# A transformer layer with mixture of experts on one core: late pages' list in three parts, two-operand split, LN2's shifts on VectorE, page 5 earlier, unread products

## The chip, the cores and the metric

The kernel runs on one core of one Trainium2 chip. The time is the device time of one execution in microseconds, lower is better; it is given as the median of several runs. Every engine (TensorE, VectorE, ScalarE, GpSimd and SyncE, which only issues DMAs) runs its own program, in the order written, and waits on semaphores.

## The reference

4 batches of 512 tokens with 128 features, all fp32. The layer adds cross attention to a context of 77 keys (16 heads of 8 features), then a feed-forward network in which each token goes to one of 8 experts, weighted by its gate.

```python
x = x + attention(layernorm(x), ctx)            # softmax(q k^T / sqrt(8)) v, then Wo and bo
n = layernorm(x)
probs = softmax(n @ router_W + router_b)        # 8 experts
e, gate = argmax(probs), max(probs)
x = x + gate * (relu(n @ W1[e] + b1[e]) @ W2[e] + b2[e])   # 128 -> 512 -> 128
```

## The kernel before

Everything is written out by hand: each engine's list of calls at the end of its block is its order of work, and a semaphore stands for each hand-over.

Attention goes batch by batch (b = 0 to 3) with four tiles of 128 tokens each. VectorE takes LN1's moments, GpSimd the inverse root (`scale`, a power) and, for batches 1 to 3, the normalised rows; for batch 0 VectorE does the shift (L1116) and the rows (L1119) itself. TensorE transposes (L703, L715), projects q (L709, L721), and computes scores twice: once per tile to find each head's maximum (`scores_for_max`, L738, reduced by VectorE in `max_tile`, L1167), and once transposed for the exponentials (`scores`, L759). The maxima are split into a high and a low part (`split_max`, L1179 and L1180) so that a product in the fast 32-bit format (L762) can subtract them; `transpose_max` (L745) waits for the split. GpSimd meanwhile builds the block of keys (`k_block`, L389) and x plus bias (`x_plus_bias`, L381). The intermediate results share four PSUM banks `mi`, whose order of users is written in `BANK_JOBS`; `take(job)` waits until the bank's earlier users have been read. Four more banks, `sc`, hold scores and later the pages.

After attention each batch gets its residual (`residual`), LN2's moments (`stats2`), inverse root and shift (`scale2` and `shift2`, on GpSimd), logits, the expert chosen (`choose`), the rank of each token within its expert (`ranks` on TensorE, `find_slots` on VectorE) and the gate (`keep_gates`, from ScalarE's `gate_exp`). Then `send` scatters the rows of four tiles to slots in memory by four indirect DMAs of GpSimd (L420), so that each group of 128 slots, a page, belongs to one expert. Batch 3 is cut into halves along this path. The sends of a batch wait for its slots, gates and normalised rows (`norm2` on GpSimd for batch 0, `norm2_next` on ScalarE for the others).

There are 23 pages. Five (`EARLY`) are sure to be full before batch 3 is known; VectorE lists them in `list_early`, and SyncE loads them as soon as the 12 sends of batches 0 to 2 have landed. The other 18 are listed in `list_late` (L1351 to L1371), after batch 3's slots, and loaded once batch 3 has landed. A page s is transposed (`transpose_page`, L909), copied by VectorE (`keep_page`, L1376), multiplied by the first layer (`up`, L922), passed through the bias and relu in two halves (`relu_low` on ScalarE, L583, `relu_high` on VectorE, L1383), multiplied by the second layer (`down`, L945), and finished by VectorE (`add_bias`, L1391, and `finish`, L1401); GpSimd writes it out by an indirect DMA (L429). ScalarE copies the expert's first-layer weights beforehand (`keep_w1`, L603). Early pages use one set of banks of `sc`; late pages use `sc` for the first layer, two banks of it each, and `mi` for transposes and second layer.

Of the kernel before, what the change touches and what calls it, by code (L numbers as in the profile page):

```python
# [56 lines left out]
def layer(nc, x, pack, pack2, ctx_rows, w1_rows, W2, out):  # L57
# [7 lines left out]
    with ExitStack() as es:  # L65
# [255 lines left out]
        def _(pool):  # L321
# [12 lines left out]
            def scale(which, b, stats_kept, mv):  # L334

                pool.wait_ge(stats_kept, b + which)
# [115 lines left out]
            shift2(0)  # L452
            norm2(0)
            scale2(1)
            shift2(1)
            send(0, (0, 4))
            scale2(2)
            send(1, (4, 5))
            shift2(2)
            send(1, (5, 8))  # L460
            send(2, (8, 11))
            scale2(3)
            shift2(3)
# [14 lines left out]
        def _(act):  # L478
# [180 lines left out]
            norm2_next(3)  # L659
            keep_w1(0)  # L660
            keep_w1(1)
            gate_exp(3)
# [17 lines left out]
        def _(pe):  # L680
# [230 lines left out]
            def up(s):  # L911
# [6 lines left out]
                if s == EARLY:  # L918
# [129 lines left out]
            logits_half(1)  # L1048
            ranks(3)
            transpose_page(0)  # L1050
# [11 lines left out]
            up(4)  # L1062
            down(3)
            down(4)

            transpose_page(EARLY)
            for s in range(EARLY, PAGES):
# [3 lines left out]
                if s > EARLY:  # L1071
                    down(s - 1)
# [3 lines left out]
        def _(dve):  # L1076
# [48 lines left out]

            def stats2(b):
                await_read(dve, "y", b, 0)
                stats(batch_tiles(b), lambda t: rows[:, t, X2:X2 + D], st2, mv2).then_inc(ln2_stats, 1)
# [465 lines left out]
```

## Time and profile before

| | us |
|---|---|
| runs shown | 164.44, 166.44, 167.6 |
| median | 166.44 |
| profiled execution, its time | 164.75 |
| its span, first to last instruction | 162.9 |
| TensorE busy, share of the span | 134.3, 82% |
| VectorE busy | 104.1, 64% |
| ScalarE busy | 77.3, 47% |
| GpSimd busy | 69.4, 43% |
| mean granted clock of TensorE | 0.928 |

The granted clock is given as a share of the full 2.4 GHz; 0.50 is the lower of its two levels, 1.2 GHz. The chain that ended last is followed back from the last instruction: at each step to what released it.

### The profile page before, as it was taken

What the parts mean: (1) busy time and instruction counts of PE and PEld (TensorE: products, weight loads), DVE (VectorE), ACT (ScalarE), POOL (GpSimd) and SP (SyncE); (2) the same over time, 40 slices, a digit from 0 to 9 for tenths busy, and PEclk for the clock granted to TensorE, in tenths of its full rate; (3) what the DMA queues carried; (4) which work ended last, traced back from release to release, by engine and by line L of the source; (5) the groups of instructions that cost most, each with busy time, mean ns of one, the idle gap of its engine ahead of it and who ended that gap; (6) DMA issues with size and microseconds to landing.
All of it is one profiled execution on the core that took longest, in us unless ns stands there. A gap on an engine that the chain in (4) does not pass through costs nothing.

```text
span 162.9 us, 3212 instructions
## 1 busy us (share of the span) xinstructions
PE 134.3 (82%) x999; PEld 100.7 (62%) x999; DVE 104.1 (64%) x389; ACT 77.3 (47%) x147; POOL 69.4 (43%) x104
## 2 busy tenths in 40 slices
PE   0379949899999999999998964279969999999910
PEld 0157736443754457756854764269959999999910
DVE  4693999650857467876666684834638776777710
ACT  3122133656574495267845317034437756767400
POOL 6388994300000000343578483073552544455550
PEclk9999999999999999999999755557999999999996
DMA  5959999999999999800121120512432133342000
GB/s 122 424 200 406 404 404 405 379 346 395 293 329 404 405 406 399 327 13 4 34 97 65 69 97 32 162 67 87 139 102 83 48 85 89 109 99 58 27 0 0
DMA packets 12672, 31.03 MB, mean 190 GB/s; under 512 B 1757, under 2 KB 4832, under 8 KB 12656
## 3 DMA queue, kind: packets, MB, share of 16 engines
q1 hardware_dynamic: 10864, 26.75, 46.3%
q0 software_dynamic: 1504, 3.17, 5.6%
q10 hardware_dynamic: 288, 0.92, 1.4%
q8 instruction: 8, 0.13, 0.4%
q14 instruction: 8, 0.07, 0.1%
HBM read 10.62 MB, written 20.66 MB: 192 GB/s over the span
## 4 chain that ended last, share of the span: by engine, by line
PE 67%; DVE 19%; issue 4%; DMA 3%; ACT 3%; POOL 1%; DVEq 0%; POOLq 0%; ACTq 0%
PE sc L922 14%; PE sc L759 9%; PE mi L945 8%; PE mi L777 7%; PE mi L738 5%; DVE nmax L1167 4%; PE sc L762 3%; PE sc L945 3%; DMA tokens<-in_x 3%; ACT probs L528 3%; PE mi L843 2%; DVE nmax_parts L1179 2%; PE mi L858 2%; PE mi L785 2%; DVE st L1097 1%
## 5 line engine op out<-in xcount | busy, mean ns | idle before, releaser
L1167 DVE TENSOR_REDUCE nmax<-mi 128x4 f32<-128x308 f32 x56 | 23.1, 472 | 18.1 <-PE mi L738 18.0
L429 POOL DMA_INDIRECT out<-out_sb,pg x23 | 22.6, 983 | 24.4 <-DVE out_sb L1401 23.5
L528 ACT ACTIVATE probs<-sc 128x1024 f32<-128x1024 f32 x24 | 23.3, 1021 | 12.4 <-PE sc L762 11.2
L922 PE MATMUL sc<-pgT,w_pg 128*128 128x128 f32 x184 | 26.3, 290 | 1.6 <-DVE hidT L1383 1.0
L922 PEld LDWEIGHTS sc<-pgT,w_pg 128*128 128x128 f32 x184 | 24.0, 203 | 2.4 <-issue 2.3
L583 ACT ACTIVATE hidT<-sc,w_pg 128x128 f32<-128x128 f32 x46 | 14.4, 364 | 23.0 <-PE sc L922 22.9
L1383 DVE TENSOR_SCALAR hidT<-sc,w_pg 128x128 f32<-128x128 f32 x46 | 14.0, 347 | 13.3 <-PE sc L922 13.3
L420 POOL DMA_INDIRECT slots<-rows,slot_no x16 | 15.9, 996 | 14.7 <-DVE rows L1297 8.7
L738 PE MATMUL mi<-k_blk,qT 32*128 32x308 f32 x112 | 21.8, 480 | 0.0
L759 PE MATMUL sc<-qT,k_blk 32*128 32x512 f32 x96 | 20.5, 633 | 1.0 <-ACT probs L528 0.9
L338 POOL TENSOR_SCALAR shift<-mv 128x4 f32<-128x4 f32 x7 | 1.4, 201 | 43.5 <-DVE mv L1101 43.3
L945 PE MATMUL mi<-w_sb,hidT 128*128 x144 | 19.2, 276 | 0.0
L603 ACT ACTIVATE w_pg<-w_sb 128x644 f32 x23 | 16.8, 738 | 2.1 <-DVE y_sb L1391 2.0
L945 PEld LDWEIGHTS mi<-w_sb,hidT 128*128 128x128 f32 x144 | 17.5, 192 | 0.3 <-issue 0.2
L738 PEld LDWEIGHTS mi<-k_blk,qT 32*128 32x128 f32 x112 | 12.1, 199 | 5.9 <-issue 3.2
L762 PE MATMUL sc<-nmaxT,selr 32*128 32x512 f32 x48 | 14.8, 740 | 0.0
L777 PE MATMUL mi<-probs,v_blk 128*32 128x512 f32 x96 | 12.4, 602 | 0.0
L759 PEld LDWEIGHTS sc<-qT,k_blk 32*128 32x128 f32 x96 | 6.9, 183 | 6.9 <-ACT probs L528 6.5
L1391 DVE SCALAR_TENSOR_TENSOR y_sb<-w_pg,pg 128x128 f32<-128x128 f32 x23 | 7.9, 343 | 0.0
L1401 DVE SCALAR_TENSOR_TENSOR out_sb<-mi,pg,y_sb 128x128 f32<-128x128 f32 x18 | 6.3, 351 | 2.2 <-PE mi L945 1.0
L339 POOL TENSOR_TENSOR rstd<-shift,c 128x4 f32<-128x4 f32 x7 | 7.2, 1025 | 0.6
L945 PE MATMUL sc<-w_sb,hidT 128*128 x40 | 6.2, 305 | 0.7 <-DVE out_sb L1401 0.7
(170 smaller groups left out, 221.1 us busy)
## 6 DMA issues: line engine op xcount, KB each, us to landing
slots<-empty SPq DMA_DIRECT2D x32, 516.0 KB, 6.6
pg<-slots SPq DMA_DIRECT2D x23, 129.0 KB, 2.1
w_sb<-in_w_rows SPq DMA_DIRECT2D x1, 2576.0 KB, 12.7
tokens<-in_x SPq DMA_DIRECT2D x3, 256.0 KB, 7.7
ctx_rep<-in_ctx_rows SPq DMA_DIRECT2D x1, 768.0 KB, 7.6
c<-in_pack ACTq DMA_DIRECT2D x1, 640.0 KB, 6.9
out<-out_sb,pg POOLq DMA_INDIRECT x23, 2.5
c<-in_pack SPq DMA_DIRECT2D x1, 351.5 KB, 4.4
```

Source lines behind the costliest of these rows:

```text
L420: pool.indirect_dma_start(slots, bass.IndirectOffsetOnAxis(ap=slot_no[:, t:t + 1], axis=0), rows[:, t, :], None).then_inc(sent[b // 3], 16)
L429: pool.indirect_dma_start(out_rows, bass.IndirectOffsetOnAxis(ap=pg[:, s % PG_BUFS, TOKEN:TOKEN + 1].bitcast(i32), axis=0), out_sb[:, s % ...
L528: nc.scalar.activation(probs[:, c * GROUPS + 2 * h:c * GROUPS + 2 * h + 2, :], sc[:, 2 * h:2 * h + 2, :], ACT.Exp, scale=SCALE).then_inc(e ...
L583: last = nc.scalar.activation(hidT[:, s % 2, c * P:(c + 1) * P], up_low(s)[:, c * P:(c + 1) * P], ACT.Relu, bias=w1_pg[:, s % W1_BUFS, FF ...
L603: nc.scalar.activation(w1_pg[:, s % W1_BUFS, :], w1_sb[:, bass.ds(experts[s] * W1_ROW, W1_ROW)], ACT.Copy).then_inc(w1_kept, 1)
L738: nc.tensor.matmul(m[:, 0:GH * CTX], qT[group(g), b % 2, t * P:(t + 1) * P], keys[group(g), :, 0:CTX], start=True, stop=True).then_inc(sig ...
L759: nc.tensor.matmul(sc[:, g, :], k_blk[group(g), b, c * P:(c + 1) * P], qT[group(g), b % 2, :], start=True, stop=False)
L762: last = nc.tensor.matmul(sc[:, g, :], selr[group(g), c * P:(c + 1) * P], nmaxT[group(g), b % 2, :], start=False, stop=True)
L777: last = nc.tensor.matmul(m[group(g), :], v_blk[:, b, c * GROUPS + g, :], probs[:, c * GROUPS + g, :], start=c != 1, stop=c != 0)
L922: last = nc.tensor.matmul(to[:, c % 2 * P:(c % 2 + 1) * P], w1_pg[:, s % W1_BUFS, c * P:(c + 1) * P], pgT[:, s % 2, :], start=True, stop=True)
L945: last = nc.tensor.matmul(down_at(s), hidT[:, s % 2, c * P:(c + 1) * P], w2_sb[:, bass.ds(experts[s] * (FC * D) + c * D, D)], start=(c == ...
L1167: V.tensor_reduce(nmax[:, t, g, :], m[:, 0:GH * CTX].rearrange("p (h k) -> p h k", k=CTX), AX.X, ALU.max, negate=True).then_inc(signal, 1)
```

## The change

- VectorE's `list_late` becomes `count_late`, `mark_late` and `number_late`. They stand behind page 0's copy, page 0's relu and bias, and page 0's finish, no longer ahead of page 0. `keep_gates(3)` moves from behind page 0's copy to behind `find_slots(3)`; on ScalarE `gate_exp(3)` moves ahead of the first weight copies.
- `split_max` makes the high part by an instruction of two operands, the maximum of `nmax` and itself, in place of a copy.
- LN2's variance plus epsilon (`keep_variance`) and shift (`shift2`) are computed by VectorE; GpSimd keeps the power alone. `shift2(b)` stands behind `centre_logits` or `normalise_most` in VectorE's order.
- Page 5 (`EARLY`): its transpose stands ahead of the second layer of page 3, its weight copy ahead of page 4's relu, and the loop of late pages now also does page 4's second layer and finish. The two pairs of `sc` banks swap, so that the wait for page 4's result moves from page 5's first layer to page 6's.
- TensorE runs products whose result nobody reads: `warm_up` 8, 8, 1 and 1 (512 columns, zeros) around the projections at the start; `stay_warm` 2, 3 and 14 (384 columns) ahead of the last `Y` transposes, of `ranks(2)` and of `ranks(3)`; `stay_warm_for_pages` 8 ahead of page 0.

What each computes is unchanged. The diff, cut to its core:

```diff
         def up_low(s):
-            return sc[:, 0 if s < EARLY else s % 2, 0:2 * P]
+            return sc[:, 0 if s < EARLY else (s - EARLY) % 2 * 2, 0:2 * P]
         def up_high(s):
-            return sc[:, 1 if s < EARLY else 2 + s % 2, 0:2 * P]
+            return sc[:, 1 if s < EARLY else (s - EARLY) % 2 * 2 + 1, 0:2 * P]
...
             def scale2(b):
-                r, s, last = scale(1, b, ln2_stats, mv2)
-                last.then_inc(ln2_scaled, 1)
-            def shift2(b):
-                pool.wait_ge(ln2_scaled, b + 1)
-                r, s = rstd[:, 1, b * TT:(b + 1) * TT], shift[:, 1, b * TT:(b + 1) * TT]
-                set_shift(r, s, b, mv2).then_inc(ln2_shifted, 1)
+                pool.wait_ge(ln2_stats, b + 1)
+                nc.gpsimd.tensor_tensor(rstd[:, 1, b * TT:(b + 1) * TT], shift[:, 1, b * TT:(b + 1) * TT], neg_half,
+                                        ALU.pow).then_inc(ln2_scaled, 1)
...
             norm2_next(3)
+            gate_exp(3)
             keep_w1(0)
             keep_w1(1)
-            gate_exp(3)
...
             relu_low(3)
+            keep_w1(EARLY)
             relu_low(4)
-            keep_w1(EARLY)
             keep_w1(EARLY + 1)
...
+            def stay_warm_for_pages(n):
+                pe.wait_ge(exp_done, PAIRS * CHUNKS * BATCH)
+                for _ in range(n):
+                    nc.tensor.matmul(sc[:, 3, 0:GKP], selr[:, 0:P], selr[:, :], start=True, stop=True)
...
-                if s == EARLY:
+                if s == EARLY + 1:
                     pe.wait_ge(out_kept, EARLY)
...
+            pe.wait_ge(parts_zero, 1)
+            warm_up(8)
             project_k()
+            warm_up(8)
             project_bias()
+            warm_up(1)
             transpose_x_half(0)
+            warm_up(1)
             transpose_x_half(1)
...
+            stay_warm(("Y^T", 3, 0), 2)
             transpose_sums_half("Y", 0)
             transpose_sums_half("Y", 1)
+            stay_warm(("rk", 2, 0), 3)
             ranks(2)
...
+            stay_warm(("rk", 3, 0), 14)
             ranks(3)
+            stay_warm_for_pages(8)
             transpose_page(0)
...
             up(4)
+            transpose_page(EARLY)
             down(3)
-            down(4)
-            transpose_page(EARLY)
             for s in range(EARLY, PAGES):
                 if s + 1 < PAGES:
                     transpose_page(s + 1)
                 up(s)
-                if s > EARLY:
-                    down(s - 1)
+                down(s - 1)
...
+            def keep_variance(b):
+                own = slice(b * TT, (b + 1) * TT)
+                V.tensor_scalar(shift[:, 1, own], mv2[:, own, 1], EPS, 1.0, ALU.add, ALU.mult).then_inc(ln2_stats, 1)
...
+            def shift2(b):
+                own = slice(b * TT, (b + 1) * TT)
+                dve.wait_ge(ln2_scaled, b + 1)
+                V.scalar_tensor_tensor(shift[:, 1, own], mv2[:, own, 0], -1.0, rstd[:, 1, own], ALU.mult,
+                                       ALU.mult).then_inc(ln2_shifted, 1)
...
-                link(V.tensor_copy(hi, nmax[:, :, :, :]))
+                link(V.tensor_tensor(hi, nmax[:, :, :, :], nmax[:, :, :, :], ALU.max))
...
             choose(3)
             find_slots(3)
-            list_late()
+            keep_gates(3)
             keep_page(0)
-            keep_gates(3)
+            jumped = count_late()
             keep_page(1)
             relu_high(0)
             add_bias(0)
+            counted = mark_late(jumped)
             keep_page(2)
             relu_high(1)
             add_bias(1)
             finish(0)
+            number_late(counted)
             keep_page(3)
...
             finish(2)
+            keep_page(EARLY)
             relu_high(4)
             add_bias(4)
             finish(3)
-            finish(4)
-            keep_page(EARLY)
```

## Rows read from the trace of the kernel before

**Rows 1.** Chain that ended last, whole run: start, us, engine and line.
```profile
51.12 0.86 PE mi L721 x2
...
75.41 0.23 PE sc L762 x4
...
122.23 0.89 PE sc L922 x8
...
147.06 0.89 PE sc L922 x8
```

**Rows 2.** The same chain, 0 to 30 us.
```profile
11.61 1.84 PE mi L709 x4
13.45 1.33 PE mi L738 x4
...
14.81 4.12 DVE nmax L1167 x11
...
21.49 2.85 DVE nmax_parts L1179
...
24.64 0.66 PE mi L745 x4
```

**Rows 3.** Single lines of VectorE: ns least/median/most, first and last start.
```profile
L1179 DVE CAST nmax_parts<-nmax x4: 195/196/2919, 21.4 to 64.4; 128x64 fp32r<-128x64 f32 x4
...
L1116 DVE SCALAR_TENSOR_TENSOR shift<-mv,rstd x2: 147/262/377, 8.2 to 10.1; 128x2 f32<-128x2 f32 x2
...
L1259 DVE TENSOR_TENSOR mean_part<-col_sum,mv x4: 191/192/216, 70.0 to 97.7; 128x32 f32<-128x32 f32 x4
```

**Rows 4.** Order of time, 0 to 27 us: start, us in all, instructions.
```profile
5.15 1.40 PE L697 MATMUL mi<-c 128*128 128x308 f32 x2 [5.15 <-DMA c<-in_pack]
...
8.11 0.50 POOL L395 CAST selr<-c 128x384 fp32r<-128x384 f32 x1
...
18.01 2.50 POOL L381 TENSOR_TENSOR tokens<-tokens,bo 128x512 f32<-128x512 f32 x2
...
21.73 0.60 PE L715 MATMUL mi<-c,xn 128*128 128x128 f32 x4
21.78 2.49 POOL L381 TENSOR_TENSOR tokens<-tokens,bo 128x512 f32<-128x512 f32 x2
```

**Rows 5.** Windows 92, 112, 115 us: busy per engine, granted clock, DMA share.
```profile
92.00:93.00 1.00, 1.00 (x6) 1.00 (x6) 0.42 (x1) 0.00 (x0) 0.50 (x1) 0.50 0.00 0
...
112.00:113.00 1.00, 1.00 (x10) 1.00 (x9) 0.49 (x2) 0.04 (x1) 0.00 (x0) 0.90 0.00 0
...
115.00:120.00 5.00, 4.28 (x36) 3.93 (x36) 2.44 (x8) 2.60 (x6) 2.32 (x3) 1.00 0.37 111
```

**Rows 6.** Chain, 84 to 125 us.
```profile
91.41 1.83 PE mi L812 x8
...
102.42 0.30 DVE cmp_any L1351
...
105.76 1.74 PE sc L922 x8
...
116.36 1.14 PE sc L922 x8
```

**Rows 7.** Order of time, 76 to 125 us; in brackets idle time before.
```profile
96.39 1.06 POOL L339 TENSOR_TENSOR rstd<-shift,c 128x4 f32<-128x4 f32 x1
...
98.17 1.09 POOL L420 DMA_INDIRECT slots<-rows,slot_no  x1 [0.17 <-issue]
...
99.99 0.64 PE L875 MATMUL mi<-one_hot,c 128*128 128x32 f32 x2 [3.52 <-DVE upto L1290]
...
103.22 0.45 PE L909 MATMUL sc<-c,pg 128*128 128x128 f32 x1 [1.35 <-DMA pg<-slots]
...
106.27 0.96 POOL L420 DMA_INDIRECT slots<-rows,slot_no  x1 [7.00 <-DVE rows L1297]
```

**Rows 8.** GpSimd alone in order of time, 5 to 80 us.
```profile
69.49 1.77 POOL L375 TENSOR_SCALAR rows<-rows,rstd,shift 128x128 f32<-128x128 f32 x4
```

More of the change, by code:

```diff
@@ L334, in scale @@
             def scale(which, b, stats_kept, mv):
-                pool.wait_ge(stats_kept, b + which)
+                pool.wait_ge(stats_kept, b)
                 r, s = rstd[:, which, b * TT:(b + 1) * TT], shift[:, which, b * TT:(b + 1) * TT]
@@ L451, in _ @@
             scale2(0)
-            shift2(0)
             norm2(0)
             scale2(1)
-            shift2(1)
             send(0, (0, 4))
             scale2(2)
-            send(1, (4, 5))
-            shift2(2)
-            send(1, (5, 8))
+            send(1, (4, 8))
             send(2, (8, 11))
             scale2(3)
-            shift2(3)
             send(2, (11, 12))
@@ L1124, in stats1 @@
                 stats(batch_tiles(b), lambda t: x_in[:, t, :], st1, mv1).then_inc(ln1_stats, 1)
+            def keep_variance(b):
+                own = slice(b * TT, (b + 1) * TT)
+                V.tensor_scalar(shift[:, 1, own], mv2[:, own, 1], EPS, 1.0, ALU.add, ALU.mult).then_inc(ln2_stats, 1)
             def stats2(b):
                 await_read(dve, "y", b, 0)
[L1128 removed]
+                link(stats(batch_tiles(b), lambda t: rows[:, t, X2:X2 + D], st2, mv2))
+                keep_variance(b)
             def stats2_half(h):
@@ L1132, in stats2_half @@
                 tiles = batch_tiles(LAST)[half_tiles(h)]
-                last = stats(tiles, lambda t: rows[:, t, X2:X2 + D], st2, mv2)
+                moments = stats(tiles, lambda t: rows[:, t, X2:X2 + D], st2, mv2)
                 if h:
-                    last.then_inc(ln2_stats, 1)
-                else:
-                    note(last)
+                    link(moments)
+                    keep_variance(LAST)
+                else:
+                    note(moments)
+            def shift2(b):
[3 more added lines that the diff above has]
+                                       ALU.mult).then_inc(ln2_shifted, 1)
             def keep_values(b):
@@ L1345, in prepare_last, with count_late @@
                 link(V.tensor_scalar(leap[:, :], leap[:, :], float(HOME), None, ALU.add))
-            def list_late():
-                late = PAGES - EARLY
+            late = PAGES - EARLY
+            def count_late():
                 dve.wait_ge(seeded, BATCH)
@@ L1354, in list_late, with mark_late, number_late @@
                 link(V.tensor_tensor(rest[:, :], begun[:, :], done[:, 0:EXPERTS], ALU.subtract))
[L1355 to L1358 removed]
+                note(V.tensor_tensor_scan(rest_end[:, :], ones[:, 0:EXPERTS], rest[:, :], 0.0, ALU.mult, ALU.add))
+                return note(V.tensor_tensor(jump[:, :], leap[:, :], rest[:, :], ALU.subtract))
+            def mark_late(jumped):
+                need(jumped)
+                link(V.tensor_tensor(past_late[:, :, :], rest_end[:, :].unsqueeze(1).to_broadcast([P, late, EXPERTS]),
                                      page_no[:, 0:late].unsqueeze(2).to_broadcast([P, late, EXPERTS]), ALU.is_le))
[L1360 to L1362 removed]
+                note(V.tensor_tensor(jumps_late[:, :, :], past_late[:, :, :],
+                                     jump[:, :].unsqueeze(1).to_broadcast([P, late, EXPERTS]), ALU.mult))
                 with nc.allow_low_precision("counts are whole numbers below 9"):
[L1364 to L1365 removed]
+                    return note(V.reduce_sum(owner_late[:, :], past_late[:, :, :], AX.X))
+            def number_late(counted):
+                need(counted)
                 moved = note(V.reduce_sum(moved_late[:, :], jumps_late[:, :, :], AX.X))
[L1367 removed]
                 V.tensor_scalar(page_exi[:, EARLY:PAGES], owner_late[:, :], EXPERTS - 1, None, ALU.bitwise_and).then_inc(late_kept, 1)
```

17 lines of the change are left out of this document (5 added, 12 removed).

## The prediction

> **What bounds the kernel now.** I read the chain that ended last first, then the table of windows with the granted clock, then the order of time around each place that the diff touches.
>
> From 122 us on the chain is nothing but TensorE: 18 late pages, each a block of 0.89 us for the first layer, one of 0.89 us for the second and a transpose of 0.11 us [rows 1]. Between 122.23 and 147.06 us 13 pages pass, 1.91 us each [rows 1]; nothing of that stretch is edited, and its 40.7 us (122.2 to 162.9) stay. The change can win only ahead of 122.23 us, and there are four places.
>
> The first is the start. The four projection products of 256 columns took 1.84 us, 0.46 each, where products of 512 columns later took 0.43 each [rows 1, 2]: TensorE was at its lower level (1.2 GHz) here, whatever the granted clock prints for these first microseconds. The first score products behind them took 1.33 us, and VectorE's reductions, which then bind, could begin only at 14.81 us [rows 2].
>
> The second is the split of the maxima. Its cast took 2.85 us of the chain [rows 2]; the same line's other three runs took 0.196 us [rows 3]. While it ran, GpSimd worked without a break, from 18.01 us to 24.27 us (six instructions, first and last pair shown), and the cast ended 0.06 us behind the last of them [rows 4]. So it was held by GpSimd, not by its own work. Between 24.6 and 91 us TensorE is the chain with short pieces of others, so what is won ahead of it is handed on; the output homes are written long before anyone needs them.
>
> The third is 91 to 112 us. The granted clock is 0.50 from 92 us and comes back in the window 112 to 113 [rows 5]. The chain goes there through TensorE (the output projection of the last batch 1.83 us, page 0's first layer 1.74 us at the low level, against 0.89 us for such a block later) and through VectorE: the late pages' list, begun at 102.42 us, stands before page 0's copy until 104.97 us [rows 1, 6]. Page 0 had been there since 103.22 us [rows 7].
>
> The fourth is the change from early to late pages: page 4's first layer begins at 116.36 us, page 6's at 122.23 us, 5.87 us for what is 3.8 us in the steady stretch [rows 1, 6].
>
> **The change part by part.**
>
> *Products at the start.* Eight products of 512 columns begin once VectorE has cleared the operand (1.4 us). Nothing in the trace shows such products back to back on the whole array; the nearest is the quartet of the same kind on four row groups, 0.23 us at the full level [rows 1]. I take 0.23 us each, 0.46 at the lower, so eight end at 5.1 us, as the first operands land (5.15 us) [rows 4]. The next eight lie under the wait for the second constants at the full level; at the lower one they would hold the bias product and the first transposes by up to 1 us, once. What is won at the full level: 0.9 us of the 1.84, 0.7 of the 1.33, 0.3 of the two transposes and their copies: 1.9 us, so the reductions begin near 12.9 us. Bounds: nothing, and 2.2. The sixteen reductions behind are VectorE's own 6.6 us and only move.
>
> *The split with two operands.* It now comes at about 19.5 us, in the middle of GpSimd's run. Is a two-operand instruction held too? For it: the only two-operand instruction that met a long GpSimd instruction, LN1's shift at 8.25 us, took 0.377 us against 0.147 us for its twin, and ended with GpSimd's cast (8.61 us) [rows 3, 4]. Against it: LN2's mean product of batch 0, of two operands too, began at 70.0 us inside GpSimd's normalisation (69.49 to 71.26 us) and took at most 0.216 us, where its least is 0.191 us [rows 3, 8]. So either it isn't held, and then TensorE is next: its transposes of batch 2, ended at 22.33 us [rows 4], end at 20.4; or high and low part each wait for the GpSimd instruction under way, and the transposes of the maxima begin near 21.3 us. In place of 24.64 us [rows 2] that is 4.2 or 3.3 us for both places together; I take 3.7. If it is held to the end of the run as the cast was, both places are worth nothing: the rival below.
>
> The Trainium skill, "SBUF — State Buffer", Who interferes with whom, says that a VectorE instruction with two SBUF inputs contends with a GpSimd instruction that reads SBUF, and that the later one fully blocks. By that rule the edit changes which lock is wanted and not that one is wanted. The 0.377 us agrees, the 0.216 us hardly.
>
> *LN2's shifts.* VectorE gets a variance instruction and a shift for each batch, GpSimd loses three of its four. On VectorE's part of the chain are batch 2's shift, batch 3's variance and its shift, each about 0.2 us by their neighbours of 128x4 to 128x32 [rows 3]: +0.6. GpSimd's path to the last send of batch 2 gets shorter: its power took 96.39 to 97.45 us and the send went out at 98.17 [rows 7]; without one instruction before it and two behind, but with gates 0.2 us later, the send goes out near 97.6. Batch 0's normalisation comes about 1 us later, under 7 us of slack before its sends.
>
> *Unread products at 88 to 103 us.* At 384/512 of 0.23 us, 0.17 us each, 0.35 at the lower level. The 2 and 3 lie in gaps of 0.5 us. The 14 are 2.4 us in the gap of 3.52 us before the last ranks [rows 7]; at the lower level 4.9 us, 1.4 too long. The 8 for the pages are 1.4 us, about the gap between the ranks and page 0; at the lower level 1.2 too long. If they hold the clock, the projection gives 0.8 us and the ranks (99.99 us to the slots just ahead of 102.42) 0.85 us [rows 6, 7].
>
> *What is late next at page 0.* VectorE: -0.8 for the projection, +0.6 for LN2, -0.85 for the ranks, then the gates: free near 101.7 us. But page 0 comes 5.05 us behind its last send (98.17 to 103.22 us) [rows 7], now 102.6. So DMA is late next, and of all that only 2.3 us arrive: page 0's first layer begins near 103.4 in place of 105.76 us [rows 6]. Part one of the list no longer stands in front of it.
>
> *Early pages.* Three blocks at the low level (pages 0 and 1 and page 0's second layer; the first, 1.74 us, is shown) become 0.89 each: 2.6 us [rows 6]. The list's 2.55 us (102.42 to 104.97) are now spread; VectorE was busy 2.44 us of 5 there [rows 5], and laid out by hand beside blocks of 0.89 us they cost 0.1 us. Uncovered they would cost 2.55; they can't win anything themselves. Page 5: its sends start once the gates are kept, which moves from 106.27 us [rows 7] to about 102.4, so they land near 109 and page 5 is in at 111.5, just when TensorE has ended page 4's first layer. The step from page 4 to page 6 is then four blocks of 0.89, two transposes and one wait of 0.45 us for page 4's result (it moved from page 5 to 6): 4.3 in place of 5.87, -1.6. Together -4.1. ScalarE copies page 5's weights before page 4's low half; that has 1.2 us of room.
>
> **Sum.** -3.7 - 2.3 - 4.1 = -10.1 us. Waits stay between 96 and 102 us, so I give back 0.6 us for a clock that falls once and late: -9.5. The profiled execution took 164.75 us (span 162.9 and 1.85 around it): 155.25. It lies 1.7 us below the median 166.44; as part of that spread may be the clock's, which the change steadies, I add half, 0.75: **156.0 us**.
>
> **Rivals.**
>
> *The split is held as before* (18%). GpSimd's run ends at 24.27 us whatever comes earlier, so the 3.7 us of start and split go: 159.7 us. For it: the cast began at 21.49 us and waited across two boundaries between GpSimd's instructions; against it: it needed a way to write as well. The Trainium skill's rule above gives this time, if the lock isn't let go at such a boundary.
>
> *The clock falls anyway* (15%), because waits and very small products still fill 88 to 102 us. Then ranks end 1.4 us later than before, the eight products add 2.8 us, page 0 begins 0.7 us late, the three blocks stay slow, and only start, split and page 5 count: -3.7 + 0.7 - 1.6 = -4.6, 160.9 us. Against it: the products themselves fill 95 to 101 us and in the trace the level came back at 112 us behind 3 us without a wait [rows 5].
>
> *Slower: the products don't stream* (2%). If a product on the whole array costs what a full-precision one of 512 columns costs (0.86 us at the full level [rows 1]), the 22 are 14.3 us in gaps of about 4.8 us: +9.5 us before page 0; and the sixteen at the start, 13.8 us from 1.4 us on, hold the first transposes by 5.8 us: about 170 us. Before page 0 alone it eats all gains from 0.68 us for 384 columns on. Against it: the quartet's 0.23 us.
>
> *All as forecast* (62%), within 153.4 and 158. The rest (3%) is for page 5's transpose standing in TensorE's queue ahead of page 3's second layer: each microsecond that page 5 is later than 111.5 us costs one.
>
> Range 153.4 to 160.8: low without the 0.6 and 0.75, with the split free and the start at 2.2; high with either of the first two rivals. What a measurement of this kernel tells from no change is about 2% (3.3 us): faster 0.96, same 0.02, slower 0.02.
>
> **What would show it.** The projection products near 0.22 us per 256 columns and the first reduction before 13 us; the split's first line at 0.2 us or up to 1.3, and its transposes at 20.4 to 21.3 us, or at 24.6 if I am wrong; granted clock at 1.00 from 91 to 102 us; page 0's transposes released by DMA, not VectorE; no 1.5 us hole before page 5; a tail of 40.7 us from page 6. The prediction is wrong if the split still takes 2 us or more, if ranks or page 0 wait for unread products, or if page 5's load is what TensorE waits for.

## The result and the profile after

The changed kernel takes 163.72 us (median of 20 runs, 160.42 to 165.05); the kernel before, beside it, 166.07 us (20 runs, 164.37 to 168.22). The ratio is 0.9751 with a 95% interval of 0.9712 to 0.979: faster, by 2.35 us between the medians and 4.1 us by the ratio, of 10.4 that were forecast. The ratios here and below are made from the runs within 1.5% of their kernel's fastest (7 of the changed kernel's 20), and so can differ from the ratio of the medians (here 0.986); where the two say different things, both are given. The profiled execution took 162.22 us, span 160.4, mean granted clock 0.971; before it was 164.75, 162.9 and 0.928. The forecast for it was 155.25 us, so 7.0 us are to be found.

The chain of the kernel after, 11 to 29 us (start, us, engine and line). Line numbers have moved: the reductions are L1182, the split L1194 and L1195, the transposes of the maxima L741.

```profile
11.33 0.46 PE mi L705 x2
11.80 0.70 PE mi L705 x2
12.50 0.73 PE mi L734 x4
13.25 4.12 DVE nmax L1182 x11
...
19.93 4.39 DVE nmax_parts L1194
24.35 0.23 DVE nmax_parts L1195
24.63 1.06 PE mi L741 x4
25.68 1.56 PE mi L734 x7
...
28.93 1.03 ACT probs L519
```

The start did what it should: projection and first score products are shorter, and VectorE's reductions begin at 13.25 us in place of 14.81 [rows 2]. Then the high part of the split takes 4.39 us of the chain, more than the 2.85 before [rows 2], and the transposes of the maxima begin at 24.63 us, where they began at 24.64. Both places together are worth nothing. The order of time of the same stretch shows what it waits beside:

```profile
1.44 3.78 PE L675 MATMUL sc<-nmax_parts 128*128 128x512 f32 x8 [1.44 <-DVE nmax_parts L1424]
...
17.98 2.50 POOL L377 TENSOR_TENSOR tokens<-tokens,bo 128x512 f32<-128x512 f32 x2
...
19.85 4.46 DVE L1194 TENSOR_TENSOR nmax_parts<-nmax 128x64 fp32r<-128x64 f32 x1
...
20.43 1.36 POOL L385 TENSOR_TENSOR k_blk<-kT,c 128x308 f32<-128x308 f32 x2
...
21.75 2.48 POOL L377 TENSOR_TENSOR tokens<-tokens,bo 128x512 f32<-128x512 f32 x2
...
24.63 1.06 PE L741 MATMUL mi<-c,nmax_parts 128*128 128x128 f32 x4 [3.86 <-DVE nmax_parts L1195]
```

GpSimd's instructions follow each other without a break from 17.98 to 24.23 us, and the high part ends (24.31) just behind the last of them. TensorE had nothing to do for 3.86 us, and that had a second price, in the windows (busy per engine, then granted clock, DMA share and GB/s):

```profile
23.00:24.00 1.00, 0.00 (x0) 0.00 (x0) 1.00 (x1) 0.00 (x0) 1.00 (x2) 1.00 1.04 409
24.00:25.00 1.00, 0.37 (x2) 0.38 (x3) 0.96 (x5) 0.00 (x0) 0.23 (x1) 0.87 1.02 405
25.00:26.00 1.00, 1.00 (x7) 0.67 (x8) 0.97 (x7) 0.28 (x1) 0.00 (x0) 0.50 1.03 409
...
97.00:102.00 5.00, 2.71 (x20) 2.60 (x19) 3.41 (x24) 2.83 (x7) 2.28 (x3) 1.00 0.15 53
102.00:106.00 4.00, 3.21 (x19) 2.51 (x18) 2.28 (x13) 0.46 (x2) 1.92 (x2) 1.00 0.72 198
106.00:107.00 1.00, 0.32 (x2) 0.28 (x2) 1.00 (x4) 1.00 (x3) 0.79 (x1) 0.83 0.39 142
107.00:108.00 1.00, 1.00 (x6) 1.00 (x7) 0.73 (x4) 0.10 (x1) 0.70 (x2) 0.50 0.28 103
```

Behind the idle stretch the granted clock is 0.50 from 25 us (1.2 GHz), so the transposes take 1.06 us in place of 0.66 [rows 2] and the first exponential begins at 28.93 us, 1.25 later than before (27.68). In the late part the clock now holds from 91 to 106 us, where it was 0.50 from 92 to 112 [rows 5], and then falls once, in front of page 1's first layer. The chain, 98 to 123 us:

```profile
98.46 2.98 DMA slots<-rows,slot_no
...
102.16 2.28 DMA pg<-slots
...
104.86 0.96 PE sc L918 x8
...
106.75 2.04 PE sc L918 x8
108.80 1.56 PE sc L941 x8
...
114.35 1.13 PE sc L918 x8
...
117.85 0.61 DVE hidT L1403 x2
...
118.74 0.36 DVE out_sb L1421
...
119.24 1.13 PE sc L918 x8
...
120.53 1.15 PE mi L941 x8
```

The landmarks against before: page 0's first layer at 104.86 (before 105.76), page 4's at 114.35 (116.36), page 6's at 119.24 (122.23) [rows 1, 6], the end at 160.4 (162.9). So the 2.5 us of the span come as +1.3 up to 91 us (the last output projection begins at 92.72, before at 91.41 [rows 6]), -2.2 up to page 0, -1.1 up to page 4, -1.0 up to page 6, and +0.5 in the tail, which is 41.2 us against 40.7. Page 0's first layer stands behind page 1's transpose in TensorE's order, and the transposes of both wait for their page's load:

```profile
103.78 0.30 PE L905 MATMUL sc<-c,pg 128*128 128x128 f32 x1 [0.32 <-DMA pg<-slots]
...
104.55 0.30 PE L905 MATMUL sc<-c,pg 128*128 128x128 f32 x1 [0.47 <-DMA pg<-slots]
```

SyncE, which issues the page loads, has a row of its own in the view of waits (waited for, us in total, times, longest), 100 to 120 us:

```profile
SPq L230 <- DVE page_adr L1391: 7.4, 1, 7.4
```

`page_adr` is the last product of the list's third part, begun at 111.27 us and ended at 111.45. Page 5's load, the first that reads an address from the list, goes out only 1.07 us later, at 112.52, and its transpose runs at 115.31.

### The profile page after: what moved, and what is told of

Read it like the earlier page. It is cut to its first block, busy times and chain, and to the rows that moved or that the text cites. A ratio compares the mean times of both kernels' runs of the same rounds, so it can differ in the third digit from the quotient of the medians.

```text
span 160.4 us, 3298 instructions
## 1 busy us (share of the span) xinstructions
PE 140.9 (88%) x1044; PEld 105.5 (66%) x1044; DVE 106.4 (66%) x397; ACT 77.4 (48%) x147; POOL 66.8 (42%) x92
## 4 chain that ended last, share of the span: by engine, by line
PE 68%; DVE 12%; DMA 7%; issue 4%; POOL 3%; ACT 3%; SPq 1%; DVEq 0%; POOLq 0%; ACTq 0%
PE sc L918 14%; PE sc L755 9%; PE mi L941 9%; PE mi L773 7%; PE mi L734 5%; DVE nmax L1182 4%; DMA tokens<-in_x 4%; PE sc L758 3%; DVE nmax_parts L1194 3%; PE sc L941 3%; ACT probs L519 3%; PE mi L839 2%; DMA slots<-rows,slot_no 2%; POOL slots L416 2%; PE mi L854 2%
## 5 line engine op out<-in xcount | busy, mean ns | idle before, releaser
L1182 DVE TENSOR_REDUCE nmax<-mi 128x4 f32<-128x308 f32 x56 | 23.0, 470 | 17.7 <-PE mi L734 17.7
L425 POOL DMA_INDIRECT out<-out_sb,pg x23 | 22.5, 979 | 24.5 <-DVE out_sb L1421 24.2
L918 PE MATMUL sc<-pgT,w_pg 128*128 128x128 f32 x184 | 25.6, 284 | 1.2 <-DVE hidT L1403 0.7
L918 PEld LDWEIGHTS sc<-pgT,w_pg 128*128 128x128 f32 x184 | 23.1, 197 | 1.9 <-issue 1.2
L755 PE MATMUL sc<-qT,k_blk 32*128 32x512 f32 x96 | 21.1, 656 | 1.2 <-ACT probs L519 1.1
L365 POOL TENSOR_TENSOR rstd<-shift,c 128x4 f32<-128x4 f32 x4 | 4.1, 1028 | 41.6 <-DVE shift L1131 41.6
L734 PEld LDWEIGHTS mi<-k_blk,qT 32*128 32x128 f32 x112 | 11.6, 192 | 5.7 <-issue 3.2
L755 PEld LDWEIGHTS sc<-qT,k_blk 32*128 32x128 f32 x96 | 7.4, 193 | 7.3 <-ACT probs L519 6.8
L675 PE MATMUL sc<-nmax_parts 128*128 128x512 f32 x18 | 7.8, 580 | 1.4 <-DVE nmax_parts L1424 1.4
L675 PEld LDWEIGHTS sc<-nmax_parts 128*128 128x128 f32 x18 | 5.0, 283 | 2.8 <-DVE nmax_parts L1424 1.4
```

The lines of the kernel that those rows point to most:

```text
L425: pool.indirect_dma_start(out_rows, bass.IndirectOffsetOnAxis(ap=pg[:, s % PG_BUFS, TOKEN:TOKEN + 1].bitcast(i32), axis=0), out_sb[:, s % ...
L734: nc.tensor.matmul(m[:, 0:GH * CTX], qT[group(g), b % 2, t * P:(t + 1) * P], keys[group(g), :, 0:CTX], start=True, stop=True).then_inc(sig ...
L755: nc.tensor.matmul(sc[:, g, :], k_blk[group(g), b, c * P:(c + 1) * P], qT[group(g), b % 2, :], start=True, stop=False)
L918: last = nc.tensor.matmul(to[:, c % 2 * P:(c % 2 + 1) * P], w1_pg[:, s % W1_BUFS, c * P:(c + 1) * P], pgT[:, s % 2, :], start=True, stop=True)
L1182: V.tensor_reduce(nmax[:, t, g, :], m[:, 0:GH * CTX].rearrange("p (h k) -> p h k", k=CTX), AX.X, ALU.max, negate=True).then_inc(signal, 1)
```

## The experiments

Times are medians of 6 runs beside 11 runs of the kernel before on the same chip (165.87 to 166.0 us); the range follows in brackets.

**What lets the split go.** Theory: it is held by GpSimd's run of back-to-back instructions, whatever its form. Rivals: it is the form with two operands; or it is each single instruction of GpSimd.

The changed kernel with the plain copy again:

```diff
-                link(V.tensor_tensor(hi, nmax[:, :, :, :], nmax[:, :, :, :], ALU.max))
+                link(V.tensor_copy(hi, nmax[:, :, :, :]))
```

> The changed kernel with one line as it was: the high part by a copy of one operand. Theory 1 (both forms are held until GpSimd first has a gap): nothing changes, the split's first line still takes 4.4 us (19.9 to 24.3 us) and the time is that of the changed kernel, 163.7 us, within 0.6. Theory 2 (the two-operand form made it worse, as it was held 4.4 us where the copy was held 2.9): the copy ends sooner, by up to 1.5 us, and the time is near 162.

163.2 us (161.21 to 164.53), ratio 0.975 [0.9686, 0.9813]. VectorE in order of time:

```profile
19.69 4.55 DVE L1194 CAST nmax_parts<-nmax 128x64 fp32r<-128x64 f32 x1
```

The copy waits just as long, and the ratio is that of the change as made (0.9751). The new form neither helps nor harms.

The changed kernel with GpSimd's work for later batches behind the split:

```diff
             value_ones()
-            x_plus_bias(0)
-            x_plus_bias(1)
-            k_block(2)
-            k_block(3)
-            x_plus_bias(2)
-            x_plus_bias(3)
             scale1(3)
             norm1(3)
+            pool.wait_ge(nmax_split, 2)
+            k_block(2)
+            k_block(3)
+            x_plus_bias(0)
+            x_plus_bias(1)
+            x_plus_bias(2)
+            x_plus_bias(3)
```

> The changed kernel with GpSimd's two key blocks and four x plus bias moved behind the second split, so that GpSimd has nothing to do during the first. Theory 1 (the split is held by GpSimd's instructions): the high part takes 0.2 us, the transposes of the maxima begin at 20.6 us in place of 24.6, the clock doesn't fall at 24 us (1.2 us more), and the time is 163.7 - 5.2 = 158.5 us. Theory 3 (it is held by something else, a wait that the profile doesn't show): still 4 us, 163.7 us.

158.12 us (155.35 to 160.18), ratio 0.944 [0.9378, 0.9503]: 5.6 us less than the change as made in the median, 5.2 by the ratio. The high part in this kernel:

```profile
21.45 0.21 DVE L1195 TENSOR_TENSOR nmax_parts<-nmax 128x64 fp32r<-128x64 f32 x1
```

The transposes of the maxima begin at 22.37 us in this profile, not at the expected 20.6. It is of the slowest of the six runs, and its start was slow too: the projections took 1.74 us, at the lower level in spite of the products ahead of them. In the profile of the same order of GpSimd further below (third part early) they took 1.17 us, and the transposes begin at 20.69.

The changed kernel with one gap in GpSimd's run, and all its work where it was:

```diff
+            pool.wait_ge(nmax_split, 1)
             k_block(2)
```

> The changed kernel with one added wait: GpSimd waits for the first split between x plus bias of batch 1 (ends 20.5 us) and key block 2. Theory 1: the high part is let in at the gap, 20.5 us, takes 0.7 us from 19.85, the transposes begin near 20.9 us, and the time is about 0.3 us above that of the kernel with all of it moved. If a held instruction is let in at any boundary anyway, nothing changes from 163.7 us.

158.85 us (157.3 to 159.49), ratio 0.9549 [0.9495, 0.9603]: 4.9 us less than as made in the median, 3.4 by the ratio. The order of time:

```profile
18.25 2.52 POOL L377 TENSOR_TENSOR tokens<-tokens,bo 128x512 f32<-128x512 f32 x2
...
20.10 0.75 DVE L1195 TENSOR_TENSOR nmax_parts<-nmax 128x64 fp32r<-128x64 f32 x1
...
21.18 1.37 POOL L385 TENSOR_TENSOR k_blk<-kT,c 128x308 f32<-128x308 f32 x2 [0.42 <-DVE nmax_parts L1196]
```

GpSimd's instruction under way ends at 20.77, GpSimd stops for 0.42 us, and the high part is done at 20.85. With a gap it waits for one instruction; without one, for the whole run. That is the decisive pair: same work, same order, same form, 0.75 us against 4.46. In the six profiles in which the run has no gap, that of the kernel before among them, the high part begins between 19.69 and 21.41 us and always ends 0.06 to 0.08 us behind the run. It isn't the DMA traffic: its share is 1.01 to 1.04 between 20 and 22 us in this profile as in that of the change as made.

The kernel before with GpSimd's work moved in the same way (same edit as above, nothing else):

> The kernel before with one edit: GpSimd's key blocks 2 and 3 and x plus bias moved behind the second split; split by a copy, no unread products. Theory 1 (the hold alone): the cast takes 0.2 us in place of 2.9, the transposes begin at 22 us in place of 24.6, 166.0 - 2.6 = 163.4 us. If the copy would be held by something else than GpSimd: 166 us.

162.64 us (161.93 to 163.64), ratio 0.9833 [0.9785, 0.9881], with this split:

```profile
21.03 0.18 DVE L1180 CAST nmax_parts<-nmax 128x64 fp32r<-128x64 f32 x1
```

Reordering alone is worth 3.2 us in the median to the kernel before (2.8 by the ratio); its first exponential begins 2.9 us earlier (24.82). Which is worth more, that one move or the whole change as made, isn't settled: by the medians the move (3.2 us against 2.35), by the ratios the change (0.9751 against 0.9833, with intervals that touch).

**What the start is worth.** The changed kernel without the 18 products of the start:

```diff
-            pe.wait_ge(parts_zero, 1)
-            warm_up(8)
             project_k()
-            warm_up(8)
             project_bias()
-            warm_up(1)
             transpose_x_half(0)
-            warm_up(1)
             transpose_x_half(1)
```

> The changed kernel without the 18 unread products at the start. Theory 1 (the split waits for the end of GpSimd's run at 24.3 us, so the products win nothing and their longer wait of TensorE lets the clock fall at 24 us): transposes of the maxima at 24.6 us as before, clock not fallen there, time 1.2 us lower, 162.5 us. Rival (the products keep some use for the clock later): 163.7 us or more.

162.51 us (161.14 to 163.37), ratio 0.9783 [0.9736, 0.9829]. The time is the expected one, its reason wasn't seen. The high part:

```profile
21.15 3.18 DVE L1189 TENSOR_TENSOR nmax_parts<-nmax 128x64 fp32r<-128x64 f32 x1
```

It comes 1.3 us later and ends at the same time. The clock behind it falls here too, at 25.7 us: its first exponential begins at 29.02 us (28.93 with the products), and at 75 us the two profiles are 0.1 us apart. TensorE was idle for 2.57 us ahead of that fall; in the kernel before it was idle for 2.31 us and the level held. So it isn't the longer wait alone, 3.86 us in the change as made, that lets the clock fall. With the split held the products buy nothing. The 1.2 us between the medians are not in the ratios (0.9783 against 0.9751). They come later, where this profile has the clock at 1.00 through the pages; whether the missing products have a part in that isn't shown.

The same removal where the split is free (from the kernel "more products", below):

> The kernel with more products (157.3 us) without the 18 at the start. Now that GpSimd doesn't hold the split, the start counts: reductions begin at 14.6 us in place of 13.1, so 1.5 us more, 158.8 us. Rival (the products are worth nothing even so, as TensorE's transposes of batch 2 or GpSimd's rows bind): 157.3 us.

160.13 us (158.74 to 160.81), ratio 0.9625 [0.9575, 0.9675]: 2.8 us more than with them in the median, 2.0 by the ratio, against 1.5 expected. In its profile the first score products come 0.9 us later (13.62 against 12.71), the transposes of the maxima 2.9 us later (23.88 against 20.98). The first of the windows between:

```profile
19.00:20.00 1.00, 1.00 (x6) 1.00 (x7) 1.00 (x4) 0.01 (x1) 0.00 (x0) 0.53 1.03 405
```

Without the split's wait TensorE itself is the chain to 24 us, and its clock is at 0.50 from 19 to about 22.5 us; with the products it is 1.00 there. That the missing products are the reason for this second fall isn't shown: the kernel before with GpSimd's work moved has none either, and its clock is 1.00 there.

Nor do the products raise the level each time. Of the 13 profiles with them, the projections took 1.13 to 1.17 us in ten and 1.70 to 1.74 in three. Without the products, in four profiles, they took 1.71 to 1.84.

**The clock at the pages.** The changed kernel without its 27 late products (2, 3, 14 and 8):

```diff
-            stay_warm(("Y^T", 3, 0), 2)
...
-            stay_warm(("rk", 2, 0), 3)
...
-            stay_warm(("rk", 3, 0), 14)
...
-            stay_warm_for_pages(8)
```

> The changed kernel without its 27 unread products from 88 us on (those at the start stay). Theory 4 (they hold the clock through 92 to 106 us, worth the projection's 0.8 us and part of the early pages; the ranks and their own length are hidden under the load of page 0): granted clock 0.5 from about 92 us, time 1.5 to 3 us above the changed kernel, 165.2 to 166.7 us. Rival (they win nothing, as page 0 waits for its load either way and the clock falls at 106 us in spite of them): 163.7 us or less.

163.74 us (163.33 to 164.63), ratio 0.9882 [0.9839, 0.9925]: outside the expectation by the median, inside it by the ratio. The medians are equal, but the best run is 2.9 us worse (163.33 against 160.42), and by the ratio the late products are worth 2.2 us. The products as they stand hold the clock through the pages in some runs and lose it in others (mean clock of the changed kernel's runs 0.939 to 0.975, without the late products 0.92 to 0.939). Windows without them:

```profile
97.00:102.00 5.00, 0.24 (x2) 0.19 (x2) 4.24 (x28) 1.91 (x6) 3.03 (x3) 0.72 0.22 79
102.00:106.00 4.00, 2.47 (x11) 2.14 (x12) 1.56 (x8) 1.23 (x2) 0.57 (x1) 0.50 0.58 140
```

In this profile the level holds to 99 us without any late product, where it fell at 92 in the kernel before, and the last projection takes 1.16 us with the late products and without. What the late products hold is the stretch behind 99 us; what holds the level before it isn't shown.

The changed kernel, split still held, with 27 products ahead of `ranks(3)`, 12 ahead of page 0 and 5 ahead of page 1's first layer:

```diff
-            stay_warm(("rk", 3, 0), 14)
+            stay_warm(("rk", 3, 0), 27)
-            stay_warm_for_pages(8)
+            stay_warm_for_pages(12)
...
             transpose_page(2)
+            stay_warm_for_pages(5)
             up(1)
```

> The changed kernel with GpSimd's work where the change has it, and 27, 12 and 5 unread products in place of 14, 8 and none. If the clock that falls near page 0 is the second part of the miss, it stays at 1.00 from 88 us on, the spread between runs narrows, and the time is 1.3 us lower, 162.3 us; the split still takes 4.4 us. If it is not: 163.7 us.

161.84 us (160.93 to 162.44), ratio 0.9781 [0.973, 0.9832]. Its windows:

```profile
102.00:106.00 4.00, 3.52 (x24) 3.25 (x23) 2.21 (x12) 0.51 (x1) 1.81 (x2) 1.00 0.75 197
106.00:108.00 2.00, 2.00 (x16) 1.82 (x14) 1.67 (x7) 1.25 (x3) 1.39 (x3) 1.00 0.24 87
```

With TensorE busy through the waits the clock doesn't fall in this profile, page 6's first layer begins 0.9 us earlier (118.36 against 119.24), and the runs draw together (6 within 1.5 us, against 20 within 4.6). The median is 1.9 us lower, the best run isn't (160.93 against 160.42), nor is the ratio (0.9781 against 0.9751): the products do away with the slower runs and don't make the quick ones quicker.

The freed kernel (GpSimd later) with 12 and 5 products for the pages; the 14 stay:

> The kernel with GpSimd's work moved, with 12 unread products ahead of page 0 in place of 8 and 5 more between page 2's transpose and page 1's first layer. Theory 6 (the clock falls at 106 us behind waits for page 0 and for its relu): in runs in which it would fall there it now holds, 2 us won in these, mean 0.5 to 1.5 us lower, 157.2 us. Rival (the products now end behind page 0's load, or the clock falls earlier in the 2.3 us gap of the last ranks): 158.1 us or up to 0.7 more.

157.31 us (156.76 to 158.25), ratio 0.9505 [0.946, 0.955]: 0.8 less than without in the median, and again 1.5 us wide in place of 4.8. By the ratio it isn't quicker (0.9505 against 0.944, with intervals that overlap).

**The list and page 5.** The freed kernel with the third part of the list straight behind the second:

```diff
             counted = mark_late(jumped)
+            number_late(counted)
...
             finish(0)
-            number_late(counted)
```

> The kernel with GpSimd's work moved (158.1 us), and the list's third part directly behind its second, ahead of page 1's copies, in place of behind page 0's finish. Theory 5 (once the clock holds, page 5's load waits for the list's last part, 108.7 us, plus 0.9 us of SyncE's register loads and 3.3 us of load, and TensorE waits for it): the list is ready 2.5 us earlier, page 5's load then starts at the landing of batch 3's last send, TensorE no longer waits for it, time 0.8 to 1.2 us lower, 157.1 us. Rival (0.65 us more of VectorE's work ahead of page 1 is paid in full): 158.7 us.

157.88 us (156.46 to 160.52), ratio 0.9477 [0.9419, 0.9535]. The 0.24 us to 158.12 are not resolved. The mechanism shows in the profiles alone: in the chain of the freed kernel page 5's load stands as follows, and with the edit it is not on the chain.

```profile
108.48 0.19 DVE page_adr L1392
108.69 0.87 SPq L230
...
109.72 3.33 DMA pg<-slots
```

The line of SyncE (SPq) is its reading of the address, 0.87 us. In the profile of "more products", with the third part as late, the load isn't on the chain either.

"More products" with the whole list in one piece ahead of page 0's copy, as before the change:

```diff
             keep_gates(3)
+            number_late(mark_late(count_late()))
             keep_page(0)
-            jumped = count_late()
...
-            counted = mark_late(jumped)
...
-            number_late(counted)
```

> The kernel with more products (157.3 us), with the late pages' list whole again ahead of page 0's copy, behind batch 3's gates. By the prediction's step (the list hides beside the early pages; uncovered it costs up to 2.55 us): VectorE is free at 98.3 us, the list ends at 100.9, page 0's copy starts 0.7 us late, time 0.5 to 1.2 us higher, 158.1 us. Rival (what page 0 loses, page 5 wins back, as its list is ready 6 us earlier and TensorE waits for it nowhere): 157.3 us.

158.99 us (157.11 to 160.51), ratio 0.95 [0.9438, 0.9561]: 1.7 us more in the median, nothing by the ratio (0.9505). In the profiles page 0's first layer begins 0.58 us later (101.66 against 101.08) and page 6's 0.45 (114.68 against 114.23), but batch 2's last send is already 0.49 us later (93.88 against 93.39), ahead of anything that the edit touches, and the clock fell at 98 us in one profile and not in the other. What the list costs shows better beside the fastest kernel (below), where the clock held as here: from batch 2's last send to page 0's first layer 7.78 us with the list whole and 6.56 with it in parts, to page 6's 20.80 and 19.92. The two also differ in the number of products. TensorE's wait with the list whole, for page 0's copy:

```profile
101.36 0.30 PE L906 MATMUL sc<-c,pg 128*128 128x128 f32 x1 [1.72 <-DVE pgT L1398]
```

The times go with the clock: its two best-clocked runs (0.992 and 0.979) take 157.74 and 157.11 us, the others (0.954 to 0.967) 158.31 to 160.51.

"More products" with page 5's transpose, copy and layer order and the `sc` banks as before the change:

```diff
-            keep_w1(EARLY)
             relu_low(4)
+            keep_w1(EARLY)
...
-                if s == EARLY + 1:
+                if s == EARLY:
                     pe.wait_ge(out_kept, EARLY)
...
-            transpose_page(EARLY)
             down(3)
+            down(4)
+            transpose_page(EARLY)
```

> The kernel with more products (157.3 us), with page 5 as it was: its transpose and weights behind page 4's second layer, wait for page 4's result ahead of page 5. By the prediction 1.6 us are lost; by the profile after (4.9 us from page 4's to page 6's first layer in place of 5.9) 1.0 us: 158.3 us. Rival (the early transpose waits in TensorE's queue for page 5's load as much as it wins): 157.3 us.

158.55 us (156.45 to 160.59), ratio 0.9458 [0.9402, 0.9514]. The chain:

```profile
110.75 1.14 PE sc L919 x8
113.48 1.17 PE sc L942 x8
115.39 1.13 PE sc L919 x8
```

Page 6's first layer begins at 116.63. Page 4 to page 6 is 5.88 us (4.85 with page 5 early), but the tail behind page 6 is 40.7 us in place of 41.3: 0.4 us remain. The times don't resolve them: the median is 1.2 us higher, the ratio a little lower (0.9458 against 0.9505, with intervals that overlap), and the slower runs are again those at the lower clock.

**Putting it together.** GpSimd later, third part early, 27, 12 and 5 products:

> Everything that the runs pointed to: GpSimd's work moved, the list's third part behind its second, 12 + 5 products around page 0, and 27 in place of 14 ahead of the last ranks, to fill the 2.3 us in which TensorE still waited and behind which the clock fell in the last profiles. Theory 6: granted clock 1.00 through 88 to 110 us in nearly all runs, page 0's products no longer at the low level, 0.5 to 1.3 us below the kernel with more products (157.3), so 156.4 us. Rival: 27 end behind the one-hot's arrival and hold the ranks, 157.3 us or more.

156.31 us (155.88 to 157.35), ratio 0.9412 [0.9377, 0.9447]: the fastest of all, 7.4 us below the change as made, at a mean clock of 0.975 to 0.992. From it, page 5 as before:

> The best kernel so far (156.3 us, its clock steady) with page 5 as it was. By the prediction the early page 5 is worth 1.6 us: 157.9 us. By the profiles of the last runs it wins 1.0 us between page 4's and page 6's first layers and gives 0.6 us back behind page 6: 156.7 us. If the 1.2 us that the same undoing cost before was its clock alone: 156.3 us.

157.25 us (156.2 to 160.02), ratio 0.9475 [0.942, 0.9531]. Runs at a clock of 0.984 or more take 156.2 to 156.78 here and 155.88 to 156.65 there: 0.2 us between their means; the chains give 0.5 (step 5.88 against 4.86 us, tail 40.7 against 41.25). The ratios' intervals overlap. And LN2's variance and shift on GpSimd as before:

```diff
+            shift2(2)
...
             scale2(3)
+            shift2(3)
             send(2, (11, 12))
```

> The best kernel so far (156.3 us) with LN2's variance and shifts on GpSimd again. By the prediction's step page 0 waits for its last send, which goes out 0.6 us later then, while VectorE's 0.6 us less are hidden: 156.9 us. Rival (VectorE's path through batch 3 binds, and its 0.6 us are won back): 155.8 us.

157.6 us (156.84 to 158.68), ratio 0.9535 [0.9484, 0.9586]: 1.3 us more in the median, 2.0 by the ratio. From the last projection's start, batch 2's last send goes out 6.71 us later here and 5.75 in the fastest kernel, and page 0's first layer begins 13.22 us later against 12.31. GpSimd in order of time, with the power and the shift's last instruction in front of that send:

```profile
92.22 1.04 POOL L339 TENSOR_TENSOR rstd<-shift,c 128x4 f32<-128x4 f32 x1
...
93.63 0.24 POOL L343 TENSOR_SCALAR shift<-shift 128x4 f32<-128x4 f32 x1
94.04 1.09 POOL L420 DMA_INDIRECT slots<-rows,slot_no  x1 [0.17 <-issue]
```

## Why the prediction was wrong

It expected 156.0 us, within 153.4 to 160.8; 163.72 lies outside. The 7.0 us of the profiled execution, by the terms of the sum:

- **Start and split: forecast -3.7, came +1.3. This is the step that failed**, with 5.0 of the 7.0 us. Inside it the start was nearly right in this profile (reductions 1.56 us earlier, forecast 1.9), with some luck: in three profiles of 13 the projections stayed at the lower level. "The split with two operands" was wrong: it was to be free or to wait for one instruction, with the transposes at 20.4 to 21.3 us. What took place is the rival "the split is held as before": until GpSimd's run ended, over four boundaries between its instructions. I had the case in the rows (the cast of before waited across two) and held two weak rows against it: 0.377 us and 0.216 us for small instructions, the second beside a GpSimd instruction of one tensor operand, where the run in question has two. The run with the gap puts a number on the forecast: let in after one instruction, the transposes begin at 21.16 us, inside what I gave, and the kernel takes 158.85 us.
- The rival itself was priced too low. I gave it the lost 3.7 us and not what the wait does to TensorE: 3.86 us of idle, then the granted clock 0.50 from 25 us, 1.25 us more. The clock fell there in all five profiles of the changed kernel and its variants in which the split was held, after 2.57 to 4.02 us of idle, and not in the kernel before after 2.31. "Held as before" was in fact held longer, as everything ahead of it had become faster.
- Which lock it is: the high part waits as a copy (4.55 us) and as a two-operand instruction (4.46 us), and not once GpSimd pauses. The Trainium skill, "SBUF — State Buffer", Who interferes with whom, says that copies and casts can take a mode that contends with GpSimd, that an instruction with two SBUF inputs contends with a GpSimd instruction that reads SBUF, and that the later one fully blocks. That both forms wait agrees with this, and by it the edit changes only the ground for waiting; that the wait outlasts the GpSimd instruction under way, over four boundaries, is what the runs show. The 0.21 us of a two-operand instruction within GpSimd's normalisation (last fence below) doesn't agree, and there the measurement decides. I weighed the rule and went by the lesser evidence.
- **Page 0: forecast -2.3, came -2.2.** Right, and for its reason: its transpose is released by the page's DMA (0.32 us of idle), not by VectorE, and the list no longer stands in front. On the chain stands page 1's transpose behind 0.47 us of idle, put down to page 1's load in this profile and to page 0's copy in those with more late products and without the start's.
- **Clock at the pages: forecast -2.6 less the 0.6 given back for a single late fall, +0.1 for the list; came -1.1.** The mechanism was right in part (the products stream, eight in 3.78 us at the lower level; the clock holds to 106 us, though up to 99 us it held without the late products too), the size of the fall was not: page 1's first layer and page 0's second stay slow at 2.04 and 1.56 us in this profile. With more products they take 0.93 and 1.15, and the median is 1.9 us lower, though not the best run. The 0.75 us I added, for a change that steadies the clock, was short as well: the median lies 1.5 us above the profiled execution.
- **Page 4 to page 6: forecast -1.6, came -1.0**, and the tail, forecast unchanged, came +0.5. Page 4's finish stands behind page 5's relu and bias in VectorE's order, and page 6 waits for it (117.85 to 119.10 us). The tail's 0.5 us is page 6's pair of layers, 1.13 and 1.15 us with 0.16 between them, where the steady stretch has 0.89 each. (From 122.23 us on there are 17 pages in the kernel before, not the 18 that I wrote; no term of the sum uses the count.) What page 5 early is worth, net of that, is 0.4 to 0.5 us by the chains of both comparisons; no time resolves it. Page 5's load, forecast in at 111.5 us, was tied to its sends; it hangs on the list's last instruction at 111.27 us, so it was transposed at 115.31. Here that fitted; in one of the profiles with the split free it was on the chain.
- **List in parts: forecast +0.1 where whole it was uncovered.** Where the clock held, the whole list cost page 0's first layer 1.2 us and page 6's 0.9, beside a kernel with more products. Direction right; uncovered it was to cost up to 2.55, and the ratios don't resolve it.
- **LN2 off GpSimd: forecast +0.6 on VectorE, but batch 2's last send 0.6 earlier.** It went out at 98.46 us (98.17 before [rows 7]), where all ahead of it is 1.3 us late: 1.0 earlier. Page 0 hangs on it: with the move undone the best kernel loses 1.3 us in the median, and page 0's first layer comes 0.9 us later behind the last projection.
- "The clock falls anyway" and "the products don't stream" did not take place: the level held from 91 to 106 us, with TensorE busy for 11.67 of these 15, and of the 18 products of the start 0.24 us stand on the chain.

What stays open: why the clock, at the start as at the pages, holds in some runs of the same kernel and not in others; what holds it between 92 and 99 us without the late products; and whether moving the list's third part early gains anything by itself (0.24 us, unresolved).

## What to carry to other kernels

When a small VectorE instruction takes ten times its usual time beside GpSimd, look for a run of GpSimd behind which it ends. Here neither another form nor an earlier start helped; a gap in the run did, and so did moving the run behind it. Price a wait on TensorE twice, once as time and once as the clock behind it, and judge filling products by the median and the best runs both: 14 and 8 made the best runs quicker and left the median, 27, 12 and 5 lowered the median and left the best runs. A list or an address that gates a load is due when the load should leave, not when its consumer reads the data; what that is worth here wasn't resolved.

## What the hardware showed

- A 128x64 instruction of VectorE (0.20 us by itself) was held 4.46 us over four boundaries between GpSimd instructions that follow without a break, as a copy (4.55) and with two operands alike, and was let in at a gap of 0.42 us and ended 0.08 us behind the instruction under way.
- Not every VectorE instruction beside GpSimd is held. In the run that held the split, VectorE's 128x192 sum with a PSUM operand took its usual 0.34 us; and within GpSimd's normalisation, which has one tensor operand, a 128x32 product of two SBUF operands took 0.21 us, against 0.19 for the same line at 81.43 us. Four more of two SBUF operands in that same run, from 72.43 to 73.43 us, took 0.18 to 0.28. Whether the number of GpSimd's operands decides was not tried.

```profile
19.43 0.34 DVE L1159 TENSOR_TENSOR v_blk<-mi,c 128x192 f32<-128x192 f32 x1
...
71.85 1.83 POOL L371 TENSOR_SCALAR rows<-rows,rstd,shift 128x128 f32<-128x128 f32 x4 [1.85 <-DVE shift L1151]
71.94 0.21 DVE L1284 TENSOR_TENSOR lg<-lg,c 128x32 f32<-128x32 f32 x1
```

- In the first 5 us the records print a granted clock of 1.00 while eight 512-column products take 3.78 us, 0.47 each, the lower level, where the quartet of 512 columns took 0.23 at the full level [rows 1]; from 5.95 us the next eight take 3.04, 0.38 each, and the two behind them 0.47 and 0.48 by their records.
